# A third bank for probabilities in the last two groups of an attention and expert kernel, with one normalisation and one copy moved to other engines

**Profiler page.** How to read it: one execution, slowest core, us unless ns; L and a number is a source line. 1 busy time by engine, 2 the same in 40 slices (tenths; PEclk the granted TensorE clock), 3 DMA queues, 4 the chain that set the end, 5 groups by cost and what they waited for, 6 DMA issues and landing times.

```text
span 837.2 us, 14558 instructions
## 1 busy us (share of the span) xinstructions
PE 804.2 (96%) x4760; PEld 466.3 (56%) x4760; DVE 581.0 (69%) x1379; ACT 488.1 (58%) x1099; POOL 334.6 (40%) x530
## 2 busy tenths in 40 slices
PE   7899999999999999999999998899999999999994
PEld 2333333433433433433433332499999999999994
DVE  2788878878878878878878799464884444444432
ACT  3176767767767767767767767544343444344341
POOL 2312214514514514514514313455555555555532
PEclk9689999999999999999999999999999999999997
DMA  4323023223223223223223226877665556666620
GB/s 148 106 72 107 27 77 103 77 83 96 77 84 96 77 77 103 77 76 103 77 57 97 77 102 259 292 290 241 225 228 195 210 210 220 224 225 223 221 84 1
DMA packets 62083, 113.45 MB, mean 136 GB/s; under 512 B 9711, under 2 KB 48371, under 8 KB 55987
## 3 DMA queue, kind: packets, MB, share of 16 engines
q1 hardware_dynamic: 56585, 97.70, 35.2%
q0 software_dynamic: 4992, 14.43, 4.6%
q10 hardware_dynamic: 432, 0.39, 0.2%
HBM read 74.34 MB, written 13.50 MB: 105 GB/s over the span
## 4 chain that ended last, share of the span: by engine, by line
PE 85%; DVE 7%; ACT 4%; issue 1%; DMA 1%; POOL 0%; SPq 0%; ACTq 0%; POOLq 0%; DVEq 0%
PE value_bank L547 13%; PE score_bank L533 12%; PE keyed_bank L540 11%; PE keyed_bank L747 9%; PE value_bank L757 8%; PE score_bank L747 8%; PE misc L757 8%; PE misc L487 6%; PE misc L496 3%; DVE row_max L1074 3%; PE misc L506 2%; ACT store L913 2%; PE score_bank L737 1%; PE misc L482 1%; PE misc L512 1%
## 5 line engine op out<-in xcount | busy, mean ns | idle before, releaser
L1074 DVE TENSOR_REDUCE row_max<-score_bank 128x1 f32<-128x512 f32 x512 | 335.4, 680 | 79.9 <-PE score_bank L533 77.0
L913 ACT ACTIVATE store<-keyed_bank 128x512 f32<-128x512 f32 x512 | 293.2, 599 | 150.6 <-PE keyed_bank L540 147.7
L533 PE MATMUL score_bank<-store 96*128 96x512 bf16 x512 | 198.6, 392 | 5.1 <-DVE row_max L1074 4.1
L540 PE MATMUL keyed_bank<-store 99*128 99x512 bf16 x512 | 195.0, 384 | 5.7 <-ACT store L913 4.5
L533 PEld LDWEIGHTS score_bank<-store 96*128 96x128 bf16 x512 | 49.8, 98 | 158.1 <-DVE row_max L1074 119.1
L547 PE MATMUL value_bank<-store,values 128*32 128x512 f32 x992 | 132.1, 605 | 0.1
L540 PEld LDWEIGHTS keyed_bank<-store 99*128 99x128 bf16 x512 | 49.8, 98 | 89.2 <-ACT store L913 59.5
L963 ACT ACTIVATE store<-keyed_bank,wqkv_room 128x128 f32<-128x128 f32 x160 | 45.6, 370 | 77.0 <-PE keyed_bank L747 77.0
L963 ACT ACTIVATE store<-score_bank,wqkv_room 128x128 f32<-128x128 f32 x152 | 43.5, 368 | 77.0 <-PE score_bank L747 77.0
L1493 POOL TENSOR_TENSOR parts<-rest,parts 128x512 bf16<-128x512 f32 x32 | 37.0, 1158 | 103.0 <-ACT parts L876 101.9
L757 PE MATMUL value_bank<-store 128*128 x320 | 72.4, 379 | 0.0
(11 more groups left out here) (184 smaller groups left out, 1000.2 us busy)
## 6 DMA issues: line engine op xcount, KB each, us to landing
store<-w1t SPq DMA_DIRECT2D x26, 1024.0 KB, 4.9
store<-parts SPq DMA_DIRECT2D x189, 128.0 KB, 2.4
values<-w1t SPq DMA_DIRECT2D x13, 1024.0 KB, 4.8
rows_dram<-rows SPq DMA_DIRECT2D x8, 1024.0 KB, 4.5
store<-w2t SPq DMA_DIRECT2D x8, 1024.0 KB, 7.3
wqkv_room<-pack SPq DMA_DIRECT2D x39, 134.0 KB, 4.7
x_in<-x SPq DMA_DIRECT2D x8, 512.0 KB, 3.7
x_res<-x SPq DMA_DIRECT2D x8, 512.0 KB, 3.8
```

The costliest lines, as they stand in the source:

```text
L533: nc.tensor.matmul(score_bank[bank][:], QS[0:STACK, par, head, t * P:(t + 1) * P], KS[0:STACK, par, head, :], start=True, stop=True).then_ ...
L540: nc.tensor.matmul(keyed_bank[i % 2][:], KS[0:FULL, par, head, t * P:(t + 1) * P], QS[0:FULL, par, head, :], start=True, stop=True).then_i ...
L913: nc.scalar.activation(probs[:, g % 2, j, c, :], keyed_bank[i % 2][:], ACT.Exp).then_inc(s_exp, 1)
L1074: nc.vector.reduce_max(row_max[:, k, i:i + 1], score_bank[score_place(i)[0]][:], AX).then_inc(s_rowmax, 1)
```

**Timings so far.**

| what | value |
|---|---|
| median of 3 runs (lowest to highest) | 839.39 us (839.05 to 841.64) |
| the profiled execution's own time, and its span | 839.02 us, 837.2 us |
| TensorE, VectorE, ScalarE, GpSimd busy over the span | 96%, 69%, 58%, 40% |
| 506 to 533 us (27 us): TensorE, VectorE, ScalarE, GpSimd busy | 22.11, 19.69, 21.09, 11.90 us |
| 533 to 543 us (10 us): TensorE busy, share of the DMA engines | 9.09 us, 0.97 |
| 560 to 800 us (240 us): TensorE busy | 240.00 us |

**Reference program.**

```python
# x: (8, 512, 256) float32
x = x + layernorm(attention(layernorm(x)))      # 16 heads of 16, softmax over 512 keys, a rotation by batch
f = layernorm(x)                                # the features
scores = f @ centroids.T                        # 8 experts
expert = argmax(scores)
alpha = sigmoid(max(scores))
y = f + relu(h @ W1[expert].T + b1[expert]) @ W2[expert].T + b2[expert]   # h: layernorm(f) with the expert's gamma, beta
out = alpha * y + (1 - alpha) * f
x = x + layernorm(out)
```

**Patch.** From group 30 on (`WIDE_FROM`, tile 480) the keyed tiles go round three banks: the two that they had and `score_bank[2]`. Tile 480 waits until all 512 row maxima are taken. Batch six's attention is normalised by GpSimd rather than ScalarE, and its transposed features are copied by VectorE rather than ScalarE. In batch seven VectorE's routing step of a place stands behind the other work of that place. Several steps move by a place, and the first token tile's transposes stand behind the second of the four last value sums rather than behind the fourth.

```diff
+WIDE_FROM = 16 * (UNITS - 2)
+        def keyed_place(tile_no):
+            past = tile_no - WIDE_FROM
+            if past < 0:
+                return keyed_bank[tile_no % 2], 2
+            return (keyed_bank[0], keyed_bank[1], score_bank[2])[past % 3], 2 if past < 2 else 3
@@ def pe_keyed
-            wait(pe, s_exp, tile_no - 1)
-            nc.tensor.matmul(keyed_bank[i % 2][:], KS[0:FULL, par, head, t * P:(t + 1) * P],
+            bank, back = keyed_place(tile_no)
+            if tile_no == WIDE_FROM:
+                pe.wait_ge(s_rowmax, 16 * UNITS)
+            wait(pe, s_exp, tile_no - back + 1)
+            nc.tensor.matmul(bank[:], KS[0:FULL, par, head, t * P:(t + 1) * P],
@@ def pe_jobs
-            if at == (4, 0) and last:
+            if at == (4, 1) and last:
                 pe.wait_ge(s_attn, 4 * b - 1)
                 pe_totals(pe, 0, misc[0])
-            if at == (8, 0) and last:
+            if at == (8, 1) and last:
                 pe.wait_ge(s_mrest, 4 * b + 3)
                 pe_max_job(pe, b, 3, 0)
@@ TensorE, behind the batches
                 done = pe_values_sum(t, 1, 1, 3, last_bank)
+                if t == 1:
+                    pe_tok_t(pe, 0)
             done.then_inc(s_pv, 1)
-            pe_tok_t(pe, 0)
@@ def act_slot
-                nc.scalar.activation(probs[:, g % 2, j, c, :], keyed_bank[i % 2][:], ACT.Exp).then_inc(s_exp, 1)
+                nc.scalar.activation(probs[:, g % 2, j, c, :], keyed_place(16 * u + i)[0][:], ACT.Exp).then_inc(s_exp, 1)
@@ def act_jobs
-                if at in ATTN_NORMED_AT:
+                if at in ATTN_NORMED_AT and not last:
-                if at in ((14, 1), (14, 3)):
+                if at in ((14, 1), (14, 3)) and not last:
+        def dve_feats_t(dve, b, c):
+            dve.wait_ge(s_fT_ps, 2 * b + c + 1)
+            nc.vector.tensor_copy(featsT[:, c, :], misc[1 - c][:]).then_inc(s_fT, 1)
@@ def dve_between
-            if last:
-                dve_early(dve, at)
+            if last and at in ((14, 1), (14, 3)):
+                dve_feats_t(dve, b - 1, c // 2)
...
+            if last:
+                dve_early(dve, at)
@@ def dve_early
-            if at == (4, 2):
+            if at == (4, 3):
                 dve_counts(dve)
+            if at == (8, 0):
+                dve_full(dve)
             if at == (8, 1):
-                dve_full(dve)
                 dve_places(dve)
@@ def pool_batch, behind pool_scale(pool, 1, b - 1, s_amom, steps)
+            if last:
+                pool.wait_ge(s_res, 16 * b)
+                for t in range(TILES):
+                    pool_normalise(1, t, rows[:, t, DIM:ROW], attn[:, 1 - par, t, :], s_attn_n)
```

**After the run.** New time over old: 1.0028, so close to no change.

The changed kernel takes 842.15 us (median of 7 runs, 840.71 to 843.24) against 839.39 us before: the ratio is 1.0028, with a 95% interval from 1.0017 to 1.0039. It is slower by 2.8 us, and above the range that was forecast. The profiled execution took 841.72 us, its span is 839.9 us. The interval of the ratio is about 1 us to either side. The ratios in this text are of fast runs alone, and differ a little from the quotients of the medians beside them.

The account below looks back on a forecast made before the run. TensorE was taken to bound the kernel from 560 to 800 us. The first expert product starting at 536.4 instead of 538.34 gains 1.9 us, less 0.3 for GpSimd: 837.8 us against 839.39, range 836.0 to 840.6.

Parts of the forecast that it names:

- GpSimd beside VectorE: Batch seven's routing: GpSimd's four back-to-back normalisations of 1.23 us and its residual adds slow VectorE's steps; 0.3 us taken off the gain.
- The strongest way to the other side: GpSimd holds each small VectorE step for most of a normalisation; routing and gather end 3 us later, time 840.6 us.
- the earlier product ahead of the feature transposes: Batch seven's last two groups: VectorE's product at 526.15 comes 1.2 us earlier, plus about 0.45 us of filled VectorE wait.
- the third bank and ScalarE's lighter load: Behind the feature transposes: ScalarE loses four normalisations and two copies, the third bank removes waits from its exponentials; 1 us gained.
- the last value sums: On TensorE before the first expert product: they would start near 530.4 us instead of 533.03.
- The wait for the first token tile between the second and third value sum: TensorE stops there about 1.3 us, because the tile's gather hangs on the routing and stays ready only at 533.5.
- The end moves by as much as the start of the first expert product: TensorE is busy all the time from 560 to 800 us, so a gain at that product's start, 538.34 us, reaches the end.

**Why the prediction was wrong.**

It forecast 837.8 us, 1.6 us faster; the kernel takes 842.15 us, 2.8 us slower. The main cause is GpSimd's normalisation of batch six's attention: given back to ScalarE, all else as changed, the time is 838.31 us, ratio 0.9985 to the kernel before; moved alone into the kernel before it makes 841.49 us, ratio 1.0040. The two parts together make 1.0025, and 1.0028 was measured, which agrees within the intervals. In the traces the move costs 2.5 us between VectorE's last row maximum and TensorE's first expert product (32.16 us with it, 29.69 without).

**GpSimd beside VectorE, taken as 0.3 us: the step that failed.** It cost 2.5 us in that stretch. The prediction had seen that a residual add of GpSimd stretches a VectorE operation (0.77 us in place of 0.36), and looked for the danger in the four normalisations of 1.2 us. Their cost was small: no VectorE operation that met one grew by more than 0.3 us. What it didn't ask is what the faster supply does to the adds behind them. With ScalarE normalising, each add waited for its tile and the adds stood 0.2 to 0.9 us apart; with GpSimd normalising, all four tiles are ready and the adds run without a gap for 2.77 us. VectorE's comparison of slots, a step of the routing (which works out where the tokens go), started 0.2 us before that run, during another GpSimd operation that ran straight into it, and took 3.43 us in place of 1.09; with the move made alone, the run caught an operation on 24 columns, which took 3.03 us in place of 0.18. With the same work in another order on GpSimd, each add behind its own normalisation, no routing operation took more than 0.72 us, the stretch fell to 30.50 us, and the time to 838.82 us, ratio 0.9996. So the run of adds explains 1.7 of the 2.5 us; the other 0.8 stays where GpSimd normalises, and was not traced further. The delay reaches the end by two ways. The routing feeds TensorE's 24 small products, which now ran at VectorE's pace, 3.87 us in place of 1.29, with all the attention's keyed products (the scores with the maxima taken off) queued behind them. And it makes the index by which GpSimd gathers the first expert's tokens, which came 2.2 us later behind the last row maximum than before.

The Trainium skill, in "SBUF — State Buffer", section "Who interferes with whom", says that a VectorE instruction with two SBUF inputs contends with a GpSimd instruction that reads SBUF; its section "SBUF: two separate sides" says that whichever starts first gets the shared port pair for the whole instruction. If the pair came free behind each add, the comparison would lose one add, an estimate of 0.7 us. The traces agree that the two contend, and differ in the size: VectorE waited 2.8 us, through all four adds (3.43 us in place of the 0.59 that the comparison takes where it meets none), and hardly at all through a normalisation, which reads SBUF as well: a two-input operation among the four took 0.36 us. The measurement decides.

**The strongest way to the other side had the right engine and the wrong operations.** It put 840.6 us on normalisations that hold each small step. One step was held, once, by the run of adds.

**What the rest brings up to the first expert product: right in sum, in part by luck.** From the earlier product ahead of the feature transposes, the third bank and ScalarE's lighter load, the prediction summed a gain of 1.9 us there without GpSimd's part. With ScalarE normalising, the stretch from the last row maximum to that product is 29.69 us in place of 31.82 in the kernel before: 2.1 us. Its terms were off in both directions. The product that the feature transposes wait for came 1.9 us earlier (forecast 1.65), but the last value sums only 2.2 us earlier (forecast 2.6), so the 1 us that was given to the third bank and ScalarE behind the transposes was 0.3 there. The wait for the first token tile between the second and third value sum was forecast as 1.3 us and measured 0.56 us there, 1.04 us in the changed kernel. The two misses cancel; none of the terms was tried by itself.

**"The end moves by as much as the start of the first expert product": wrong by up to 1.5 us.** With ScalarE normalising, TensorE waited 1.53 us right behind that product, for a ScalarE copy queued behind a wait of 5.42 us for a DMA. The prediction had read that TensorE never idles from 560 us on, and passed over the 20 us ahead of it. With that copy moved ahead the wait is gone from the trace (298.75 us to the end in place of 300.42), but the median stayed, at 838.43 against 838.31 us. In the changed kernel itself the wait was 0.35 us, so this is not what made it slower.

**A step not priced.** TensorE's products for the routing's totals stand a place later in batch seven, and in the changed kernel's trace it takes 14.26 us from ScalarE's copy at 494.29 us to the last row maximum, where the kernel before took 13.77 from the same copy (at 492.75). That is 0.5 us; that the moved products cause it was not tried.

**Still open.** Behind the start, the traces of the changed kernel and of the one before differ by 1.0 us (0.30, 0.34 and 0.33 in three stretches), the medians by 2.8. Two traces can't settle that: 22 runs of the kernel before, in one comparison, took 838.07 to 842.47 us. The start is not ruled out either. With 24 in place of 18 warm-up products at the start of both kernels, the first score product came at 24.7 and 24.9 us in the traces and the medians still differed by 2.5 us; but of the six runs of the changed kernel with 24 of them the trace is of the fastest. The three with a mean granted clock of 0.983 took 842.07 to 842.38 us, the three with 0.984 to 0.986 took 840.28 to 841.20. The mean doesn't tell where the clock was low: in all eight traces it is 0.50 for about 14 or 17 us from near 30 us on, and again for 7 to 9 us at the end, where TensorE has no work left. In the one trace where TensorE's clock fell in the last groups (to 0.81 and 0.77 in two stretches of 4 us, with GpSimd's normalisation moved alone), it fell while TensorE did little but the 24 late products; in the changed kernel's trace the same late products left it at 1.00. Where the unprofiled runs of the changed kernel lose their further 1.5 us was not shown.

**What to carry to other kernels.**

When work moves to another engine, ask what it does to the operations queued behind it there: tiles that were ready one by one become ready together, and a run of GpSimd adds without a gap can hold one VectorE operation to the end of the run, however small the operation. Where both engines must work, put between GpSimd's two-input operations others that VectorE can pass, as the normalisations were here. A gain read at a point on the way to the end counts only when the first waits behind that point are read too.

**What the runs showed of the hardware.**

- Four adds of GpSimd in a row (two SBUF inputs each, 2.77 us in all) held one VectorE operation for 2.8 us, the same on 408 columns (3.43 us in place of 0.59) and on 24 (3.03 us in place of 0.18); four normalisations in a row (one tensor input, 4.84 us) held no VectorE operation by more than 0.3 us.
- With a normalisation between the adds, each add held what met it only to about its own end, for 0.4 to 0.5 us. VectorE operations with one tensor input were held as well: a cast on 128x24 took 0.69 us in place of 0.18.
- TensorE's clock at the start differs from run to run in the same code. The same 18 warm-up products ended at 10.0 us in the trace of the kernel before and at 8.8 in that of the changed one. Behind the shorter idle time (1.09 us) the granted clock stayed at 1.00; behind the longer one (2.42 us) it was 0.72 from 12 to 18 us, and the first score product came 1.7 us later. The trace with ScalarE's last copy moved ahead repeats this (2.35 us idle, 0.72, 26.43 us). With six more products the idle time was 0.20 and 0.58 us, and the clock stayed at 1.00.
